# Last batch of an adaptive layer-norm block on one core: the gate, the FFN bias, the buffers and the order of the work

## What was changed

In the chunks of the last batch the gelu's result stays in its PSUM bank, VectorE multiplies it there by the gate row, and `x2_add` writes the residual from PSUM to one of three buffers (`xa`, `wof`, `g`). The FFN bias of these chunks is a further matmul of a two-part row, whose parts ScalarE and VectorE make, in place of GpSimd's addition. Even chunks of the last batch have a second layer-norm buffer, pieced together from free room. The last chunks use further PSUM banks. In all chunks, the multiplication by 1/D^3 with the epsilon moves from GpSimd to ScalarE. The orders of the engines in the last chunks are rewritten; TensorE's queries stand between attention products, and ScalarE changes its activation table more often.

```diff
+        ln_eps = sb("ln_eps", [P, 1])
...
+        brow = w_hi[:, K_, 0, :]
...
+            return (xa, wof, g)[(b - NCH + BLAG) % 3] if late(b) else g
...
+        def h2t(b, t):
+
+            if last_batch(b) and b % 2 == 0:
+                return (misc[:, 2, :], misc[:, 3, :], ek[:, :], bo_b[:, :])[t]
+            return h2[:, t, :]
...
+        def o_bank(b, t):
+
+            if not late(b):
+                return o_ps[t % 2]
+            return kvq_ps[t - 1] if b == NCH - 1 and t >= 2 else ta_ps[t % 2]
...
+        def f_ring(b, t):
+
+            return TT * (b - NCH + 2) + t
+
+        def f_bank(b, t):
+
+            return (o_ps[0], o_ps[1], kvq_ps[0])[f_ring(b, t) % 3] if b >= NCH - 2 else o_ps[t % 2]
...
             def ffn(b, t):
...
+                if last_batch(b):
+                    if t == 0:
+                        pe.wait_ge(blo_ok, 1)
+                    last = pe.matmul(f_bank(b, t)[:, :], sel[:, :], brow, start=False, stop=True)
+                last.then_inc(f_done, 1)
...
-            for b in range(NCH - BLAG, NCH):
-                q, f = b + 1, b - 1
-                attn(b, 0)
-                attn(b, 1)
-                attn(b, 2)
-                attn(b, 3)
-                qq(q, 0)
-                qq(q, 1)
...
+            attn(13, 0)
+            attn(13, 1)
+            qq(14, 0)
+            attn(13, 2)
+            qq(14, 1)
+            attn(13, 3)
+            qq(14, 2)
+            tx(12, 1)
+            ffn(12, 0)
+            qq(14, 3)
+            tx(12, 2)
+            ffn(12, 1)
+            tx(12, 3)
+            ffn(12, 2)
+            tx(13, 0)
+            ffn(12, 3)
...
+                to = o_bank(b, t)[:, :]
+                if not last_batch(b):
+                    when(act, out_st[t], 16 * g_free(b))
+                    to = gt(b)[:, t, :]
+                nc.scalar.activation(to, o_bank(b, t)[:, :], ACT.Gelu_apprx_tanh).then_inc(gelu_ok, 1)
...
+                act.wait_ge(sq_ok, TT * b + t + 1)
+                nc.scalar.activation(veb[:, t:t + 1], sqs2[:, t:t + 1], ACT.Identity, scale=float(D) ** -3,
+                                     bias=ln_eps[:, 0:1]).then_inc(ve_ok, 1)
...
-                nc.gpsimd.tensor_scalar(veb[:, t:t + 1], sqs2[:, t:t + 1], float(D) ** -3, LN_EPS, ALU.mult,
-                                        ALU.add).then_inc(rsb_ok, 1)
...
-            gate(15, 0)
...
-            add_bias(14, 1)
...
+            def gate_bank(b, t):
+                dve.wait_ge(rows_ld[GA], 16 * NB)
+                dve.wait_ge(gelu_ok, TT * b + t + 1)
+                nc.vector.tensor_tensor(o_bank(b, t)[:, :], o_bank(b, t)[:, :], rows[:, GA, :], ALU.mult).then_inc(gb_ok, 1)
...
             def x2_add(b, t):
...
+                    dve.wait_ge(gb_ok, TT * (b - NCH + CB) + t + 1)
+                    gated = o_bank(b, t)[:, :]
+                    when(dve, out_st[t], 16 * g_free(b))
+                    dve.wait_ge(wplo_ok, KB * NB)
...
-                nc.vector.tensor_tensor(gt(b)[:, t, :], o_ps[t % 2][:, :], gt(b)[:, t, :], ALU.add).then_inc(fin_ok, 1)
+                if not last_batch(b):
+                    dve.wait_ge(x2b_ok, TT * b + t + 1)
+                nc.vector.tensor_tensor(gt(b)[:, t, :], f_bank(b, t)[:, :], gt(b)[:, t, :], ALU.add).then_inc(fin_ok, 1)
```

More of the change, by code:

```diff
@@ L458, in attn @@
                     pe.wait_ge(wplo_ok, KB * (b // CB + 1))
-                bank = (ta_ps if late(b) else o_ps)[t % 2]
-                if t >= 2 or b > NCH - BLAG:
+                bank = o_bank(b, t)
+                if b == NCH - 1 and t >= 2:
+                    pe.wait_ge(q_ok, KB * b + t)
+                elif last_batch(b) and (b > NCH - CB or t >= 2):
+                    pe.wait_ge(x2_ok, TT * b + t - 1)
+                elif t >= 2 or b > NCH - BLAG:
                     pe.wait_ge(gelu_ok, TT * b + t - 1)
@@ L483, in tx @@
                 for kb in range(KB):
-                    last = pe.transpose(tx_ps[:, kb * P:(kb + 1) * P], h2[:, t, kb * P:(kb + 1) * P], ident[:, :])
+                    last = pe.transpose(tx_ps[:, kb * P:(kb + 1) * P], h2t(b, t)[:, kb * P:(kb + 1) * P], ident[:, :])
                 last.then_inc(xt_done, 1)
@@ L494, in ffn @@
                     pe.wait_ge(wd_ld, 32 * (b // CB))
-                if t >= 2 or late(b):
+                if b >= NCH - 2:
+                    i = f_ring(b, t)
+                    if i == 2:
+                        pe.wait_ge(q_ok, KB * NCH)
+                    else:
+                        pe.wait_ge(fin_ok, TT * (NCH - 2) + i - (1 if i < 2 else 2))
+                elif t >= 2 or late(b):
                     pe.wait_ge(fin_ok, TT * b + t - 1)
@@ L498, in ffn @@
                     pe.wait_ge(gelu_ok, TT * b + t + 3)
-                product(o_ps[t % 2][:, :],
-                        [p for kb in range(KB) for p in split3(xd_hi[:, t % 2, kb, :], xd_lo[:, t % 2, kb, :],
-                                                               wd_hi[:, kb, :], wd_lo[:, kb, :])]).then_inc(f_done, 1)
+                last = product(f_bank(b, t)[:, :],
+                               [p for kb in range(KB) for p in split3(xd_hi[:, t % 2, kb, :], xd_lo[:, t % 2, kb, :],
+                                                                      wd_hi[:, kb, :], wd_lo[:, kb, :])],
+                               stop=not last_batch(b))
+                if last_batch(b):
[3 more added lines that the diff above has]
+                last.then_inc(f_done, 1)
             def mod_row(psum, wm):
@@ L711, in _ @@
[L711 to L719, removed]
+            attn(11, 0)
+            attn(11, 1)
+            attn(11, 2)
+            attn(11, 3)
+            qq(12, 0)
+            qq(12, 1)
+            tx(10, 2)
+            qq(12, 2)
+            ffn(10, 1)
+            qq(12, 3)
+            tx(10, 3)
+            ffn(10, 2)
+            const_row(NB - 1)
@@ new lines, in _ @@
+            ffn(10, 3)
+            attn(12, 0)
+            attn(12, 1)
+            qq(13, 0)
+            attn(12, 2)
+            qq(13, 1)
+            attn(12, 3)
+            tx(11, 0)
+            qq(13, 2)
+            tx(11, 1)
+            ffn(11, 0)
+            qq(13, 3)
+            tx(11, 2)
+            ffn(11, 1)
+            tx(11, 3)
+            ffn(11, 2)
+            tx(12, 0)
+            ffn(11, 3)
+            attn(13, 0)
+            attn(13, 1)
+            qq(14, 0)
@@ new lines, in _ @@
+            attn(13, 2)
[11 more added lines that the diff above has]
+            ffn(12, 3)
+            attn(14, 0)
+            attn(14, 1)
+            qq(15, 0)
+            attn(14, 2)
+            qq(15, 1)
+            attn(14, 3)
+            qq(15, 2)
+            tx(13, 1)
+            ffn(13, 0)
@@ new lines, in _ @@
+            qq(15, 3)
+            tx(13, 2)
+            ffn(13, 1)
+            tx(13, 3)
+            ffn(13, 2)
+            tx(14, 0)
+            ffn(13, 3)
+            attn(15, 0)
+            attn(15, 1)
+            attn(15, 2)
+            attn(15, 3)
+            tx(14, 1)
+            ffn(14, 0)
+            tx(14, 2)
+            ffn(14, 1)
+            tx(14, 3)
+            ffn(14, 2)
+            tx(15, 0)
+            ffn(14, 3)
+            tx(15, 1)
+            ffn(15, 0)
+            tx(15, 2)
@@ L722, in _ @@
+            ffn(15, 1)
+            tx(15, 3)
+            ffn(15, 2)
+            ffn(15, 3)
         @block.scalar
@@ L792, in const_high, with bias_high @@
                 nc.scalar.activation(crow[:, :], ek[:, :], ACT.Identity).then_inc(chi_ok, 1)
+            def bias_high():
+                act.wait_ge(rows_ld[GBB], 16 * NB)
+                act.wait_ge(k_mm, KB * NCH)
+                nc.scalar.activation(brow, rows[:, GBB, :], ACT.Identity).then_inc(bhi_ok, 1)
             def gelu(b, t):
@@ L1029, in _ @@
             gelu(12, 1)
-            gelu(12, 2)
+            centre(12, 0)
             squares(12, 0)
-            gelu(12, 3)
+            centre(12, 1)
+            squares(12, 1)
             nc.scalar.preload_act_table_set(LN_EXP_SET)
             exp_q(13, 0)
-            squares(12, 1)
-            xd_high(11, 0)
+            nc.scalar.preload_act_table_set(GELU_SET)
+            gelu(12, 2)
+            nc.scalar.preload_act_table_set(LN_EXP_SET)
             exp_q(13, 1)
             delta_high(13, 0)
+            xd_high(11, 0)
+            delta_high(13, 1)
+            nc.scalar.preload_act_table_set(GELU_SET)
+            gelu(12, 3)
             xd_high(11, 1)
+            nc.scalar.preload_act_table_set(LN_EXP_SET)
             exp_q(13, 2)
-            centre(12, 0)
+            centre(12, 2)
             squares(12, 2)
-            delta_high(13, 1)
+            xd_high(11, 2)
             exp_q(13, 3)
-            xd_high(11, 2)
             delta_high(13, 2)
-            centre(12, 1)
-            squares(12, 3)
             xd_high(11, 3)
-            centre(12, 2)
             centre(12, 3)
             delta_high(13, 3)
```

(226 more changed lines are left out.)

295 lines of the change are left out of this document (118 added, 177 removed).

## The program it belongs to

```python
mod = (_silu(c) @ wmod)            # sa, ca, ga, sb, cb, gb of each batch
h = _layernorm(x) * (1 + ca) + sa
Q, K, value = elu(h@Wq+bq)+1, elu(h@Wk+bk)+1, h@Wv+bv
KV, Ksum = sum(K * value, rows), sum(K, rows)
V = Q * KV / (Q * Ksum + 1e-06)
x = x + ga * gelu(V @ Wo + bo)
h = _layernorm(x) * (1 + cb) + sb
xd, wd = quantized(h), quantized(weight)
x = x + gb * (xd @ wd.T + bias)
```

## Baseline

| what | before |
|---|---|
| time, median of 3 (us) | 1020.46 (1019.73 to 1020.47) |
| the profiled execution's own time (us) | 1018.04 |
| its span (us) | 1016.2 |
| TensorE matmul busy (us, share) | 986.3, 97% |
| VectorE busy (us, share) | 816.3, 80% |
| ScalarE busy (us, share) | 587.6, 58% |
| GpSimd busy (us, share) | 462.2, 45% |
| chain that ended last, TensorE's share | 82% |

### Profiler output for the unedited kernel

How to read it: one execution, slowest core, us unless ns; L and a number is a source line. 1 busy time by engine, 2 the same in 40 slices (tenths; PEclk the granted TensorE clock), 3 DMA queues, 4 the chain that set the end, 5 groups by cost and what they waited for, 6 DMA issues and landing times.

```text
span 1016.2 us, 13517 instructions
## 1 busy us (share of the span) xinstructions
PE 986.3 (97%) x4508; PEld 791.3 (78%) x4508; DVE 816.3 (80%) x1576; ACT 587.6 (58%) x969; POOL 462.2 (45%) x439
## 2 busy tenths in 40 slices
PE   6999999999999999999999999999999999999996
PEld 2567887888888888888888888888888787787775
DVE  5677759787969879796978888797887778879895
ACT  3334567656557466555746557574656765755831
POOL 0001322644617173461717355180725446577695
PEclk9999999999999999999999999999999999999998
DMA  9738555614234352443435242363523224443111
GB/s 320 270 124 291 208 207 180 215 36 152 114 121 159 124 187 101 135 179 124 156 124 166 96 151 104 127 239 124 166 111 127 94 63 135 166 145 129 58 63 63
DMA packets 47781, 148.79 MB, mean 146 GB/s; under 512 B 4680, under 2 KB 4680, under 8 KB 37984
## 3 DMA queue, kind: packets, MB, share of 16 engines
q1 hardware_dynamic: 47712, 147.93, 40.5%
HBM read 91.25 MB, written 56.66 MB: 146 GB/s over the span
## 4 chain that ended last, share of the span: by engine, by line
PE 82%; DVE 7%; POOL 4%; issue 3%; ACT 2%; DMA 1%; SPq 0%; ACTq 0%; DVEq 0%; POOLq 0%
PE kvq_ps L384 46%; PE o_ps L384 24%; PE ta_ps L384 3%; PE ta_ps L402 3%; PE tx_ps L484 2%; PE o_ps L505 2%; POOL h L1159 1%; DVE xr L1435 1%; POOL h L1155 1%; DMA wof<-wmod 1%; DVE h L1489 1%; DMA xa<-x 1%; POOL g L1168 1%; POOL xa L1141 1%; DVE hu_lo L1443 1%
## 5 line engine op out<-in xcount | busy, mean ns | idle before, releaser
L384 PE MATMUL kvq_ps<-hu_hi,w_hi 128*128 128x512 f32 x512 | 203.2, 397 | 0.4 <-DVE ek L1395 0.4
L384 PE MATMUL kvq_ps<-hu_lo,w_hi 128*128 128x512 f32 x512 | 199.7, 390 | 0.0
L384 PE MATMUL kvq_ps<-hu_hi,w_lo 128*128 128x512 f32 x512 | 199.5, 390 | 0.0
L1141 POOL TENSOR_TENSOR g<-g,rows 128x512 f32<-128x512 f32 x52 | 73.5, 1422 | 241.1 <-ACT g L804 241.1
L1155 POOL TENSOR_TENSOR h<-h,rows 128x512 f32<-128x512 f32 x64 | 98.0, 1535 | 68.2 <-ACT h L813 68.2
L384 PEld LDWEIGHTS kvq_ps<-hu_hi,w_hi 128*128 128x128 f32 x512 | 96.1, 188 | 22.6 <-DVE ek L1385 2.1
L384 PEld LDWEIGHTS kvq_ps<-hu_lo,w_hi 128*128 128x128 f32 x512 | 96.1, 188 | 20.6
L384 PEld LDWEIGHTS kvq_ps<-hu_hi,w_lo 128*128 128x128 f32 x512 | 96.2, 188 | 19.0
L761 ACT ACTIVATE xr<-kvq_ps,b_all 128x512 f32<-128x512 f32 x64 | 43.9, 686 | 110.0 <-PE kvq_ps L384 109.7
L384 PE MATMUL o_ps<-wd_hi,xd_hi 128*128 128x512 f32 x256 | 103.5, 404 | 0.1
L384 PE MATMUL kvq_ps<-hq_hi,w_hi 128*128 128x512 f32 x256 | 101.5, 396 | 1.2 <-DVE xr L1418 1.0
(11 more groups left out here) (175 smaller groups left out, 2243.3 us busy)
## 6 DMA issues: line engine op xcount, KB each, us to landing
xa<-x SPq DMA_DIRECT2D x16, 1024.0 KB, 7.0
h_spill<-hu_hi SPq DMA_DIRECT2D x16, 1024.0 KB, 9.2
h_spill<-hu_lo SPq DMA_DIRECT2D x16, 1024.0 KB, 11.1
hq_hi<-h_spill SPq DMA_DIRECT2D x16, 1024.0 KB, 4.8
hq_lo<-h_spill SPq DMA_DIRECT2D x16, 1024.0 KB, 6.9
misc<-x SPq DMA_DIRECT2D x64, 256.0 KB, 2.7
out<-g SPq DMA_DIRECT2D x52, 256.0 KB, 2.0
rows<-mod_rows SPq DMA_DIRECT2D x16, 256.0 KB, 3.9
```

The source lines that it names most:

```text
L384: last = pe.matmul(psum, a, b, start=start and m == 0, stop=stop and m == len(parts) - 1)
L1141: nc.gpsimd.tensor_tensor(gt(b)[:, t, :], gt(b)[:, t, :], rows[:, GA, :], ALU.mult).then_inc(gg_ok, 1)
```

## Measured

Faster: a run takes 1.5% less time than it did.

The changed kernel takes 1005.08 us (median of four, 1004.54 to 1005.66) against 1020.47 us for the kernel before, timed beside it: 15.4 us less, a ratio of 0.985 with a 95% interval of 0.9836 to 0.9865. The profiled execution took 1004.85 us, with a span of 1003.0 us; the spans of the two profiles differ by 13.2 us, and all that follows on stages divides those 13.2 us.

A forecast was written before the change was run, and what follows sets the result against it. The prediction took a GpSimd and VectorE chain to bound the last fifth: 12.2 of about 18 us back, less 3.7 us of bias matmuls, gives 8.5 us less, 1012 us from 1020.5, range 1004 to 1019.5 us.

The forecast's parts named there:

- The sum: Whole kernel: 12.2 us back in the last fifth less 3.7 us of bias matmuls, 8.5 us gained, 1012 us from 1020.5.
- the term for the last fifth: Last fifth, TensorE: two thirds of about 18 us of idle time and lowered clock come back, 12.2 us.
- some 18 us of idle time and lowered clock could come back in the last fifth: TensorE from 820 us: idle stretches, some 2.9 us before the last matmul ends, and about 4.4 us of lowered clock.
- the idle time belonged to a chain over GpSimd and VectorE: Last fifth: TensorE's gaps come from this chain, not the matmuls; about 50 us of passes leave GpSimd.
- a gate costs 0.68 us on VectorE and that part of it returns beside a quieter GpSimd: Last-batch chunks: sixteen gates add 2.7 us a chunk to VectorE, partly returned if its other operations run less slowed.
- a bias matmul costs 0.23 us, all on the path,: Last-batch chunks, TensorE: sixteen bias matmuls add 3.7 us to the path.
- the epsilon on ScalarE moves nothing where TensorE has no gaps: All chunks: the epsilon step's move to ScalarE acts mostly where TensorE runs without gaps and gains nothing there.
- the third residual buffer and the second norm buffer let the chain start earlier: Last chunks: these buffers, with the matmul order, let a chunk's chain start earlier; no separate size given.
- The way to the other side: Last fifth: VectorE near full becomes the limit, 10.9 us of gates on the path, 1026 us; slower had chance 0.11.

## Looking back

### Why the prediction was right in its direction and short in its size

**The main cause.** Most of the 15.4 us come from two things that pay only together. One is the gate, and with less weight the FFN bias, taken off GpSimd. The other is the rewritten lists (the written orders in which the engines work) with their banks and buffers, above all a ScalarE list in which the exponentials of the next queries run between the gelus. With gate and bias moved alone under the old lists the kernel took 1036.1 us, 17 us more than before. With the new lists, banks and buffers and both passes on GpSimd it took 1019.05 us, the same as before. With all of the change but the gelus grouped as before on ScalarE it took 1023.3 us.

The two halves need each other from chunk 12 to chunk 15's attention: there the changed kernel is only 0.3 us shorter than the kernel before, but the moves under the old lists lose 17.3 us, the new lists without the moves 10.6 us. The gain itself comes behind chunk 15's attention, 9.6 us: TensorE's idle time goes from 6.7 to 0.04 us (4.2 us of it were waits for GpSimd's dequantization) and its granted clock from 0.93 to 1.00. Of the 9.6 us, 5.5 stay with both passes back on GpSimd. A further part of about 3 us is the epsilon step on ScalarE, which alone took the kernel from 1019.2 to 1016.4 us.

**The sum** forecast 8.5 us less, and 15.4 us were measured. Of the 6.9 us between, 1.6 are the term for the last fifth, 3.1 came before the last fifth, where the sum had nothing, and 2.2 lie between the two profiled runs (13.2 us apart) and the medians. The direction was right in part by luck. No term of the sum stood for ScalarE's list, and without that list the same moves were slower than the kernel before.

**That some 18 us of idle time and lowered clock could come back in the last fifth** was right in the main. The windows of the kernel before give 2.1 us, not 2.9, for the idle time between 1000 us and the last matmul, so the sum should have been about 17.5. From chunk 11's attention to the last matmul the changed kernel needs 10.1 us less while it pays sixteen bias matmuls, 3.7 us: 13.8 us came back, where 12.2 were forecast.

**That the idle time belonged to a chain over GpSimd and VectorE** was right, but half of the matter: TensorE's longest waits at the end, 4.2 us, were for GpSimd's dequantization. With the gate alone back on GpSimd the kernel took 1013.1 us, because VectorE, in order, stood 16.9 us at the residual additions for GpSimd's gate. But the forecast did not see ScalarE's part. Once the gate holds a PSUM bank (a piece of the memory that matmuls write to) until VectorE is through, the third attention product comes later, and so does its gelu; with four gelus in front, ScalarE then holds back the queries' exponentials, and VectorE stands for these, up to 8.6 us at a time.

**That a gate costs 0.68 us on VectorE and that part of it returns beside a quieter GpSimd** was right: 0.69 us, sixteen of them 11.1 us, and yet VectorE is busy 154.0 us from 820 to 1000 us against 157.9 before. Part of what returned has another source: the residual addition now reads PSUM and takes 0.68 us, where it took 1.03 to 1.28 us in SBUF (the on-chip working memory).

**That a bias matmul costs 0.23 us, all on the path,** was right: 0.23 to 0.24 us in the chain of the last 45 us. The bias is no worse on TensorE: with it alone back on GpSimd the kernel took 1006.7 us, 1.6 us more, which is hardly told apart, although the sixteen matmuls were gone.

**That the epsilon on ScalarE moves nothing where TensorE has no gaps** was wrong, and this is the second mis-sized term: 0 forecast, about 3 us measured. The list of waits shows none of TensorE from 300 to 500 us, but some gaps between its matmuls were longer. For one of the four tiles of a middle chunk it took 0.50 to 0.57 us from the start of the transposes to the next matmul (322.84 to 323.38 us in one chunk), against 0.36 us for the others; with the epsilon moved alone it took 0.36 us for all four, and a middle chunk became 0.26 us shorter. That the small GpSimd operation stood on the way to these transposes is the likely reason; the way was not followed through the trace.

**That the third residual buffer and the second norm buffer let the chain start earlier** was not borne out where it was tried: with chunk 15's norm rows in the buffer of chunk 14 the kernel took the same 1005.1 us, and with two residual buffers 1006.5 us, which is not told apart from it.

**The way to the other side** was a real one with the wrong mechanism. It had VectorE full with gates and 1026 us; under the old lists the moved passes gave 1036.1 us, with VectorE busy only 136 of 180 us, by 10.8 us of waits for a bank and a lower granted clock (0.93 against 0.98).

What the lists, banks and buffers each gave of the 9.6 us behind the last chunk's attention was not separated: 7.6 us of it stayed with the gate back on GpSimd, 5.5 us with both passes back, none with the passes moved under the old lists.

### What to carry to other kernels

A pass moved off a crowded engine moves the moment at which its input and output buffers come free; read in each in-order list what stands behind the operation that now waits, and reorder these lists with it, or the move can cost as much as it should bring. Group ScalarE's functions by table only where none of the group waits for something late: here twelve table loads of 1.28 us were worth paying. A stage in which the busiest engine shows 100% busy and no waits (here TensorE, 200 of 200 us) can still hold gaps; compare the period of a chunk, not the busy share.

### What the runs showed of the hardware

Grouping by table lost: with the four gelus of a chunk together and twelve table loads fewer the kernel was 2% slower, some 20 us, since ScalarE had idle time for the loads and its list order held the path. The Trainium skill's page "ScalarE: Activation LUTs", in its section "Table sets: the hidden batching unit", says to batch activation calls by set; here that would have cost more than it saved. One load in the trace of the changed kernel:

```profile
894.05 1.28 ACT L1169 ACT_TABLE_LOAD   x1
```

Some of VectorE's passes on SBUF ran nearer to their shortest time beside a quieter GpSimd, others did not. The quantizing pass took 1153 ns on average from 820 to 1000 us before; in the changed kernel, in the same stretch:

```profile
L1616 DVE TENSOR_TENSOR y<-h,r 128x512 fp8e4<-128x512 f32 x12 | 9.1, 756 | 0.1
```

Over all twenty of these passes, whichever buffer they read, the mean was 815 ns. Of the queries' passes, `xr<-xr,hu_hi` went from 1055 to 686 ns, but `hu_lo<-xr,hu_hi` from 911 to 1023.

The Trainium skill's page "SBUF — State Buffer", in its section "Terms", says that VectorE and GpSimd take a shared pair of SBUF ports in turns, the loser fully blocked. The trace agrees in part: 1153 ns with GpSimd busy 129.7 us of 180 against 815 ns with 73.4, and 684 ns for the residual addition out of PSUM where it took 1030 to 1282 ns in SBUF; the `hu_lo` pass went the other way. That one pass blocked another in this way is not shown.

After TensorE had stood for 1.98 us before chunk 12's attention in the changed kernel, its next matmuls started 0.23 to 0.34 us apart, then eight in a row 0.42 to 0.43 us apart, which is the lower of its two clock levels (1.2 GHz, against 2.4), and then 0.23 again. The granted clock was 0.88 from 840 to 850 us, 0.95 from 850 to 860 us and 1.00 from there on, where the longest wait was 1.04 us. A wait alone does not settle it: in the kernel before, TensorE stood for 2.50 us before the same product, and the granted clock from 840 to 860 us stayed at 1.00.
